# The last row tile split by columns: an early part ranked and gathered, a late part by match-replace and small matrix products

## The chip, the cores and the metric

The kernel runs on one core of a Trainium2 chip. The metric is the device time of one execution in microseconds, as the median of several runs; the kernel before takes 262.37 us (three runs, 262.02 to 262.46).

## The reference

With N = 1354 nodes, C = 64 features and k = 4, the part that matters is

```
S = lap(adj)                        # A * dinv[:, None] * dinv[None, :]
S = I + t0 * S + t1 * (S @ S)       # t = sigmoid(theta)
S = lap(S)
S = S where it is among the 4 largest of its row, else 0
y = (S @ x) @ W.T + b
out = layernorm(x + y)              # over the 64 features
```

So each output row is a sum of four rows of `x @ W.T`, each times the value of S that picked it, plus a residual, and is then normalised.

## The kernel before, in words

The 1354 rows fall into T = 11 row tiles: ten of 128 rows (m = 0 to 9) and a last one of LAST = 74 rows (m = 10). For every tile TensorE (`step`, L298) forms a 128 x 1354 (or 74 x 1354) block of the matrix product in PSUM, from high and low float32r halves of both operands: 32 matrix products for each stretch of at most 512 columns. Two PSUM sets of three banks take turns, one for even and one for odd tiles. Tiles 0 and 1 are computed while the operands are built, tiles 2 to 9 in a loop, and the last tile by column chunks (`LAST_CHUNKS`): columns 842 to 1353, then 330 to 841, then 0 to 329. Each chunk has a count of its own (`chunk_done`), so its first use needn't wait for the other chunks.

For tiles 0 to 9 ScalarE copies the block out of PSUM into one of four slots of `q` (L265), which waits for the tile that used the slot four tiles ago to be ranked, and then rounds the next operand to its high half (L271, L272). GpSimd makes the low half (`low_half`, L614 to L617, with three small operations at L594 to L597). TensorE waits for that low half before its next tile.

VectorE ranks a tile (`rank`): a product with the column scale (L520), the diagonal (L505), the eight largest values of each row (L522), their positions in the row (`locate`, L513) and the weights of the first four (L514). GpSimd then issues four indirect transfers (`gather`, L627), each fetching one 64-wide row of `x @ W.T` for each row of the tile from `y_dram`; it waits for `ranked` of the tile, and for `mixed` of the tile three before. VectorE adds the four fetched rows with their weights (`mix`, L556) and takes mean and variance (L561, L563). ScalarE takes the square root (L274, L276), VectorE the reciprocal and the normalised value (`normalise`, L568, L571), and the SP queue stores the rows (L220 for tiles 0 to 9, L223 for the last).

Every engine runs its instructions in the order written. VectorE's order is: rank two tiles, then mix the two tiles before them, and so on up to rank 8, rank 9, mix 6, mix 7; then the first chunk of the last tile (`rank_part(0)`), mix 8, mix 9, `rank_part(1)`, the normalisation of tiles 0 to 9, `rank_part(2)`, and `rank_last`, which merges the three lists of maxima (L542) and looks for positions in all 1354 columns (L513). GpSimd's order is: `low_half(i + 6)`, `gather(2i)`, `gather(2i + 1)` for i = 0 to 4, then `gather(10)`. The SP queue issues, after the broadcast of the column scale (`spread(2)`, L196), the operand loads of tiles 6 to 10 (L185).

Of the kernel before, what the change touches and what calls it, by code (L numbers as in the profile page):

```python
# [5 lines left out]
def program(nc, x, adj, adj_tail, adj_t, xw_t, theta, bias, consts, out):  # L6
# [31 lines left out]
    LAST_CHUNKS = [(N - BANK, BANK), (N - 2 * BANK, BANK), (0, N - 2 * BANK)]  # L38
# [7 lines left out]
    def rows(t):  # L46
        return 128 if t < T - 1 else LAST

    with ExitStack() as ctx:
# [39 lines left out]
        part_top = sb("part_top", [128, 8 * len(LAST_CHUNKS)])  # L89

# [16 lines left out]
        unread = picked[:, :, :, :].rearrange("p s j c -> p (s j c)").bitcast(mybir.dt.bfloat16)[:, 0:N]  # L107

# [27 lines left out]
        last_picked = [sem(f"last_picked{j}") for j in range(TOP)]  # L136
        mixed, h_stats, h_moments = sem("mixed"), sem("h_stats"), sem("h_moments")
# [18 lines left out]
        def _(sp):  # L156
# [59 lines left out]
            spread(2)  # L216
            for m in range(6, T):
                load_at(m)
# [8 lines left out]
        def _(act):  # L227
# [26 lines left out]
            for m in range(T - 1):  # L254
# [14 lines left out]
                if 4 <= m + 2 < T:  # L269
# [3 lines left out]
            act.wait_ge(h_moments, T - 1)  # L273
            nc.scalar.activation(std[:, 0:T - 1], mean_var[:, 0:T - 1, 1], ACT.Sqrt, bias=eps[:, :]).then_inc(std_ready, 1)  # L274
            act.wait_ge(h_moments, T)
            nc.scalar.activation(std[0:LAST, T - 1:T], mean_var[0:LAST, T - 1, 1:2], ACT.Sqrt,  # L276
                                 bias=eps[0:LAST, :]).then_inc(std_ready, 1)
# [57 lines left out]

        @block.vector
        def _(dve):
            nc.vector.memset(eps[:, :], EPS)
            nc.vector.memset(dot[:, :], 1.0)
            nc.vector.memset(to_rows[:, :], 0.0).then_inc(cleared, 1)  # L340
# [184 lines left out]
            def rank_part(n):  # L525
# [7 lines left out]
                if n == 0:  # L533
                    add_diagonal(m, m + 1)
                else:
                    dve.wait_ge(scaled, m + 1 + n)
                nc.vector.max(part_top[0:p, 8 * n:8 * n + 8], s).then_inc(parts, 1)

            def rank_last():
                m, p = T - 1, LAST  # L540
                dve.wait_ge(parts, len(LAST_CHUNKS))
                nc.vector.max(top[0:p, m, :], part_top[0:p, :]).then_inc(maxed, 1)  # L542
                locate(m)

            def mix(m):
# [12 lines left out]
                dve.wait_ge(mixed, TOP * (m + 1))  # L558
                if m:
                    dve.wait_ge(h_moments, m)  # L560
# [13 lines left out]
            for i in range((T - 1) // 2):  # L574
                rank(2 * i)
                rank(2 * i + 1)
                if i:
                    mix(2 * i - 2)
                    mix(2 * i - 1)
            rank_part(0)  # L580
# [139 lines left out]
```

## Time and profile before

| | before |
|---|---|
| median of 3 runs | 262.37 us (262.02 to 262.46) |
| profiled execution, first to last instruction (its span) | 258.9 us |
| median less that span | 3.5 us |
| TensorE busy | 227.2 us (88%) |
| VectorE busy | 170.6 us (66%) |
| GpSimd busy | 108.8 us (42%) |
| ScalarE busy | 61.3 us (24%) |

No time is given for the profiled execution apart from its span; the 3.5 us between the span and the median are what lies around the span, taken over from the timed runs. PE is TensorE's matrix products, PEld its weight loads, DVE VectorE, ACT ScalarE, POOL GpSimd, SP SyncE; L298 is line 298 of the kernel. "Idle before" is the time for which the engine stood still in front of an instruction, with what ended it.

### The profile page before, as it was taken

Reading aid. Unit: us, or ns where it says so; the run is one execution under the profiler, and the core shown is the slowest. Engines: PE = TensorE matmul, PEld = TensorE weight load, DVE = VectorE, ACT = ScalarE, POOL = GpSimd, SP = SyncE. Lnnn points to the kernel's source line nnn. Section 1 sums busy time; section 2 is a strip of 40 time slices with the busy share of each in tenths; the row PEclk is TensorE's granted clock in tenths of the full one; section 3 lists DMA queues with packets and bytes.
Section 4 is the critical chain, followed back from the end, with each engine's and each line's share of the span. In section 5 each row is a group of like instructions: output and inputs, shape, how many; then the busy total and the mean of one; then the engine's idle time right before and its main releaser. Section 6 shows DMA issues by size and latency. Waiting matters only on the chain.

```text
span 258.9 us, 2948 instructions
## 1 busy us (share of the span) xinstructions
PE 227.2 (88%) x1078; PEld 191.1 (74%) x1078; DVE 170.6 (66%) x320; ACT 61.3 (24%) x67; POOL 108.8 (42%) x115
## 2 busy tenths in 40 slices
PE   0599999958999999997899999999999999999400
PEld 0588888847888888886788888888888888767400
DVE  0389999983888035888189967999680270296922
ACT  2697887613002022002004400400400400200000
POOL 1122243598000042001506879798897384014071
PEclk9999999995999999999999999999999999999955
DMA  5988977875499204890360411304101001001210
GB/s 154 327 269 276 299 259 226 253 269 168 139 323 392 71 32 144 289 387 39 100 251 0 133 25 33 119 16 132 25 6 27 13 0 20 0 3 20 40 18 9
DMA packets 16058, 34.35 MB, mean 133 GB/s; under 512 B 3776, under 2 KB 10086, under 8 KB 16048
## 3 DMA queue, kind: packets, MB, share of 16 engines
q1 hardware_dynamic: 14144, 31.75, 36.4%
q0 software_dynamic: 1904, 2.49, 4.8%
q8 instruction: 4, 0.07, 0.1%
q14 instruction: 6, 0.05, 0.1%
HBM read 33.51 MB, written 0.71 MB: 132 GB/s over the span
## 4 chain that ended last, share of the span: by engine, by line
PE 38%; DVE 22%; DMA 21%; issue 10%; POOL 3%; SPq 2%; ACT 2%; POOLq 1%; DVEq 0%
PE ps L298 38%; DMA a_ring<-in_adj 16%; DVE picked L462 6%; DVE b_lo L398 4%; DMA row_vec<-vec_dram 3%; POOL picked L627 2%; DVE b_hi L398 1%; DVE b_scale L349 1%; DVE at_hi L360 1%; DMA picked<-y_dram,top_at 1%; DMA vec_dram<-in_rows 1%; DVE q L368 1%; SPq L191 1%; DVE b_hi L374 1%; POOL at_lo L614 1%
## 5 line engine op out<-in xcount | busy, mean ns | idle before, releaser
L298 PE MATMUL ps<-b_hi,at_hi 128*128 128x512 f32 (+3 forms) x396 | 105.5, 374 | 6.1 <-POOL at_hi L597 2.8
L298 PE MATMUL ps<-b_lo,at_hi 128*128 128x512 f32 (+2 forms) x330 | 90.7, 374 | 0.0
L298 PE MATMUL ps<-b_hi,at_lo 128*128 128x512 f32 (+2 forms) x330 | 89.8, 371 | 0.0
L298 PEld LDWEIGHTS ps<-b_hi,at_hi 128*128 128x128 f32 (+1 forms) x396 | 69.7, 188 | 20.2 <-issue 6.0
L298 PEld LDWEIGHTS ps<-b_lo,at_hi 128*128 128x128 f32 (+1 forms) x330 | 58.6, 188 | 10.9
L298 PEld LDWEIGHTS ps<-b_hi,at_lo 128*128 128x128 f32 (+1 forms) x330 | 58.3, 188 | 10.7
L627 POOL DMA_INDIRECT picked<-y_dram,top_at x44 | 47.2, 1073 | 37.9 <-DVE h L556 15.0
L462 DVE SCALAR_TENSOR_TENSOR picked<-a_ring,row_vec 128x1354 bf16<-128x1354 f32 (+1 forms) x22 | 34.5, 1570 | 24.3 <-DMA row_vec<-vec_dram 11.4
L614 POOL TENSOR_TENSOR at_lo<-at_raw,at_hi 128x768 fp32r<-128x768 f32 x7 | 13.6, 1937 | 68.1 <-ACT at_hi L271 68.1
L265 ACT ACTIVATE q<-ps,d 128x1354 f32<-128x1354 f32 x10 | 13.9, 1392 | 116.2 <-PE ps L298 102.7
L520 DVE TENSOR_TENSOR q<-q,row_vec 128x1354 f32<-128x1354 f32 x10 | 15.8, 1583 | 32.7 <-ACT q L265 26.3
L606 POOL TENSOR_TENSOR at_lo<-at_raw,at_hi 128x256 fp32r<-128x256 f32 x20 | 15.3, 778 | 36.5 <-DVE at_hi L360 36.5
L556 DVE SCALAR_TENSOR_TENSOR h<-picked,coef,h 128x64 f32<-128x64 f32 (+1 forms) x44 | 17.5, 398 | 13.5 <-DMA picked<-y_dram,top_at 12.4
L398 DVE SCALAR_TENSOR_TENSOR b_lo<-a_ring,b_scale,b_hi 128x1354 fp32r<-128x1354 f32 x10 | 18.5, 1851 | 0.0
L242 ACT ACTIVATE b_hi<-a_ring,b_scale 128x1354 fp32r<-128x1354 f32 x12 | 17.1, 1423 | 5.5 <-DVE b_scale L349 5.4
L231 ACT ACTIVATE b_hi<-a_ring 128x1354 fp32r<-128x1354 f32 x12 | 16.0, 1332 | 5.1 <-DMA a_ring<-in_adj 3.7
L513 DVE FIND_INDEX8 top_at<-top,q 128x8 uint32<-128x1354 f32 (+1 forms) x11 | 17.2, 1562 | 0.0
L522 DVE MAX8 top<-q 128x8 f32<-128x1354 f32 x10 | 15.7, 1572 | 0.3
L284 PE MATMUL ps<-q 64*128 64x64 f32 (+1 forms) x22 | 4.8, 412 | 9.4 <-DMA q<-in_xw_t 9.4
L284 PEld LDWEIGHTS ps<-q 64*128 64x128 f32 (+1 forms) x22 | 4.6, 320 | 9.4 <-DMA q<-in_xw_t 9.4
L617 POOL TENSOR_TENSOR at_lo<-at_raw,at_hi 128x512 fp32r<-128x512 f32 x7 | 9.0, 1291 | 0.0
L594 POOL TENSOR_SCALAR at_raw<-at_raw,const_sb 128x128 f32<-128x128 f32 (+1 forms) x9 | 8.8, 981 | 0.0
(66 smaller groups left out, 95.6 us busy)
## 6 DMA issues: line engine op xcount, KB each, us to landing
a_ring<-in_adj SPq DMA_DIRECT2D x27, 677.0 KB, 5.6
at_raw<-in_adj_t SPq DMA_DIRECT2D x7, 768.0 KB
at_raw<-in_adj_t SPq DMA_DIRECT2D x24, 128.0 KB, 4.0
row_vec<-vec_dram SPq DMA_DIRECT2D x3, 677.0 KB, 3.9
a_ring<-in_adj_tail SPq DMA_DIRECT2D x2, 677.0 KB, 4.0
picked<-y_dram,top_at POOLq DMA_INDIRECT x44, 3.2
a_ring<-in_adj SPq DMA_DIRECT2D x1, 391.4 KB
q<-in_xw_t POOLq DMA_DIRECT2D x1, 354.5 KB, 8.0
```

The costliest lines, as they stand in the source:

```text
L231: nc.scalar.activation(b_hi[:, k, :], a_ring[:, k % RING, :], ACT.Copy, accum_out=rowsum[:, k:k + 1]).then_inc(rs_ready, 1)
L242: nc.scalar.activation(b_hi[:, k, :], a_ring[:, k % RING, :], ACT.Copy, scale=b_scale[:, k:k + 1]).then_inc(bh_full, 1)
L298: mm = nc.tensor.matmul(ps[0:w, base + c:base + c + cw], left[:, b, k, 0:w], right[:, k, c:c + cw], start=(k == 0 and n == 0), stop=(k == ...
L398: nc.vector.scalar_tensor_tensor(lo, a_ring[p, k % RING, :], b_scale[p, k:k + 1], b_hi[p, k, :].bitcast(f32), ALU.mult, ALU.subtract).then ...
L462: nc.vector.scalar_tensor_tensor(unread[0:p, :], a_ring[0:p, s, :], 1.0, row_vec[0:p, :], ALU.mult, ALU.mult, accum_out=dot[0:p, t:t + 1]) ...
L513: nc.vector.max_index(top_at[0:p, m, :], top[0:p, m, :], q[0:p, m % QS, :]).then_inc(ranked, 1)
L520: nc.vector.tensor_tensor(s, s, row_vec[:, :], ALU.mult).then_inc(scaled, 1)
L522: nc.vector.max(top[:, m, :], s).then_inc(maxed, 1)
L556: nc.vector.scalar_tensor_tensor(h[0:p, m, :], picked[0:p, m % GS, j, :], coef[0:p, m, j:j + 1], h[0:p, m, :], ALU.mult, ALU.add).then_inc ...
L606: pool.tensor_tensor(at_lo[:, :, k, :], at_raw[:, :, k, :], at_hi[:, :, k, :].bitcast(f32), ALU.subtract).then_inc(*ready)
L614: pool.tensor_tensor(at_lo[:, b, 0:HEAD, :], at_raw[:, b, 0:HEAD, :], at_hi[:, b, 0:HEAD, :].bitcast(f32), ALU.subtract).then_inc(lo_head, 1)
L627: pool.indirect_dma_start(picked[0:p, m % GS, j, :], None, y_dram, bass.IndirectOffsetOnAxis(top_at[0:p, m, j:j + 1], 0)).then_inc(gathere ...
```

## The change

The columns of the last tile are computed in the order 0 to 511, 512 to 895 and 896 to 1353. The first 896 columns are ranked as soon as their two chunks are there: maxima of the two lists, positions within 896 columns, and then the four gathers, which run beside the last chunk's matrix products. For the last 458 columns no positions are looked up. VectorE compares the largest four values of the late part, in falling order, with the largest four of the early part, in rising order (`early_up`, four copies by ScalarE). Late value j is among the row's four largest just when it beats early value 3 - j, so `late * (late > early_up)` holds the late winners, and `early_up * (late <= early_up) * e` the weights of the early winners. `match_replace` writes the late block with its winners set to zero; the block minus that leaves only the winners; TensorE transposes this 74 x 512 block in four pieces into PSUM, ScalarE copies it out, and four small float32 matrix products with rows 896 to 1353 of `x @ W.T` (`y_keep`, fetched early by the SP queue) sum to 74 x 64, which VectorE adds at the end of `mix(10)`.

VectorE's order changes before that too: instead of two ranks and two mixes in turn it is one rank and one mix (rank m, mix m - 1), up to mix 5, then rank 7, mix 6, mix 7, rank 8, mix 8, rank 9. The normalisation is cut into three parts (tiles 0 to 8, 9, 10). The gathers of the last tile now name all 128 partitions (rows 74 to 127 fetch row 0 and are not used).

```diff
@@ -35,7 +35,9 @@
     CHUNKS = [(c, min(BANK, N - c)) for c in range(0, N, BANK)]
     SET = BANK * len(CHUNKS)
 
-    LAST_CHUNKS = [(N - BANK, BANK), (N - 2 * BANK, BANK), (0, N - 2 * BANK)]
+    CUT = 7 * 128
+    LAST_CHUNKS = [(0, BANK), (BANK, CUT - BANK), (CUT, N - CUT)]
+    FINAL = 4
     RING = 4
     LOADS = K + T + T - RING
     QS = 4
@@ -87,6 +89,9 @@
         std = sb("std", [128, T])
         rstd = sb("rstd", [128, T])
         part_top = sb("part_top", [128, 8 * len(LAST_CHUNKS)])
+        early_up = sb("early_up", [128, TOP])
+        beats = sb("beats", [128, TOP])
+        winners = sb("winners", [128, 8])
 
         ident = const_sb[:, 0:128]
         tail_mask = const_sb[:, DIAGS:DIAGS + 2]
@@ -105,6 +110,16 @@
         y_ps = ps[:, 2 * SET:2 * SET + T * C]
 
         unread = picked[:, :, :, :].rearrange("p s j c -> p (s j c)").bitcast(mybir.dt.bfloat16)[:, 0:N]
+
+        q_flat = q[:, :, :].rearrange("p s n -> p (s n)")
+        final_at = (T - 1) % QS * N + CUT
+        final = q_flat[0:LAST, final_at:final_at + FINAL * 128]
+        rest = a_ring[0:LAST, 0, 0:FINAL * 128]
+        weight = a_ring[0:LAST, 1, 0:FINAL * 128]
+        y_keep = a_ring[:, 2, 0:FINAL * C]
+        weight_t = a_ring[:, 3, 0:FINAL * LAST]
+        weight_t_ps = ps[:, SET:SET + FINAL * LAST]
+        final_ps = ps[0:LAST, SET + BANK:SET + BANK + C]
 
         y_dram = nc.dram_tensor("y_dram", [N, C], f32, kind="Internal").ap()
         vec_dram = [nc.dram_tensor(f"vec{i}_dram", [NPAD], f32, kind="Internal").ap() for i in range(3)]
@@ -134,6 +149,9 @@
             sem("scaled"), sem("diag_added"), sem("maxed"), sem("ranked"), sem("coef_ready"), sem("parts"))
         gathered = [sem(f"gathered{i}") for i in range(GS)]
         last_picked = [sem(f"last_picked{j}") for j in range(TOP)]
+        early_turned, compared, weighed, spread_t, weight_in, kept_in, final_done = (
+            sem("early_turned"), sem("compared"), sem("weighed"), sem("spread_t"), sem("weight_in"),
+            sem("kept_in"), sem("final_done"))
         mixed, h_stats, h_moments = sem("mixed"), sem("h_stats"), sem("h_moments")
         std_ready, rstd_ready, normed, stored = sem("std_ready"), sem("rstd_ready"), sem("normed"), sem("stored")
 
@@ -214,6 +232,11 @@
             for n in range(K + T, LOADS):
                 load_a(n)
             spread(2)
+            sp.wait_ge(y_out, 32)
+            sp.wait_ge(dots_done, 2)
+            sp.dma_start(y_keep[:, 0:(FINAL - 1) * C].rearrange("p (t c) -> p t c", c=C),
+                         y_dram[CUT:(T - 1) * 128, :].rearrange("(t p) c -> p t c", p=128)).then_inc(kept_in, 16)
+            sp.dma_start(y_keep[0:LAST, (FINAL - 1) * C:], y_dram[(T - 1) * 128:N, :]).then_inc(kept_in, 16)
             for m in range(6, T):
                 load_at(m)
             sp.wait_ge(normed, T - 1)
@@ -270,11 +293,21 @@
                     act.wait_ge(at_in[b], 16 * (m // 2))
                     nc.scalar.activation(at_hi[:, b, 0:HEAD, :], at_raw[:, b, 0:HEAD, :], ACT.Copy).then_inc(hi_head, 1)
                     nc.scalar.activation(at_hi[:, b, HEAD:K, :], at_raw[:, b, HEAD:K, :], ACT.Copy).then_inc(hi_tail, 1)
-            act.wait_ge(h_moments, T - 1)
-            nc.scalar.activation(std[:, 0:T - 1], mean_var[:, 0:T - 1, 1], ACT.Sqrt, bias=eps[:, :]).then_inc(std_ready, 1)
-            act.wait_ge(h_moments, T)
-            nc.scalar.activation(std[0:LAST, T - 1:T], mean_var[0:LAST, T - 1, 1:2], ACT.Sqrt,
-                                 bias=eps[0:LAST, :]).then_inc(std_ready, 1)
+            def deviation(lo, hi):
+                p = rows(hi - 1)
+                act.wait_ge(h_moments, hi)
+                nc.scalar.activation(std[0:p, lo:hi], mean_var[0:p, lo:hi, 1], ACT.Sqrt, bias=eps[0:p, :]
+                                     ).then_inc(std_ready, 1)
+
+            deviation(0, T - 2)
+            act.wait_ge(maxed, T)
+            for j in range(TOP):
+                nc.scalar.activation(early_up[0:LAST, j:j + 1], top[0:LAST, T - 1, TOP - 1 - j:TOP - j], ACT.Copy
+                                     ).then_inc(early_turned, 1)
+            deviation(T - 2, T - 1)
+            act.wait_ge(spread_t, 1)
+            nc.scalar.activation(weight_t, weight_t_ps, ACT.Copy).then_inc(weight_in, 1)
+            deviation(T - 1, T)
 
         @block.tensor
         def _(pe):
@@ -333,10 +366,26 @@
                     mm = step(0, LAST, k, n * BANK - c, [(c, cw)])
                 mm.then_inc(chunk_done, 1)
 
+            pe.wait_ge(weighed, 1)
+            pe.wait_ge(evacuated, T - 1)
+            for t in range(FINAL):
+                mm = nc.tensor.transpose(weight_t_ps[:, t * LAST:t * LAST + LAST],
+                                         weight[:, t * 128:t * 128 + 128], ident[0:LAST, 0:LAST])
+            mm.then_inc(spread_t, 1)
+            pe.wait_ge(weight_in, 1)
+            pe.wait_ge(kept_in, 32)
+            for t in range(FINAL):
+                n = 128 if t < FINAL - 1 else LAST
+                mm = nc.tensor.matmul(final_ps, weight_t[0:n, t * LAST:t * LAST + LAST], y_keep[0:n, t * C:t * C + C],
+                                      start=(t == 0), stop=(t == FINAL - 1))
+            mm.then_inc(final_done, 1)
+
         @block.vector
         def _(dve):
             nc.vector.memset(eps[:, :], EPS)
             nc.vector.memset(dot[:, :], 1.0)
+            nc.vector.memset(top_at[:, T - 1, :], 0)
+            nc.vector.memset(winners[:, :], 0.0)
             nc.vector.memset(to_rows[:, :], 0.0).then_inc(cleared, 1)
 
             def inverse_of(k):
@@ -522,7 +571,7 @@
                 nc.vector.max(top[:, m, :], s).then_inc(maxed, 1)
                 locate(m)
 
-            def rank_part(n):
+            def scale_part(n):
 
                 m, p = T - 1, LAST
                 c, cw = LAST_CHUNKS[n]
@@ -530,17 +579,37 @@
                 dve.wait_ge(chunk_done, n + 1)
                 nc.vector.scalar_tensor_tensor(s, ps[0:p, n * BANK:n * BANK + cw], d[0:p, m:m + 1],
                                                row_vec[0:p, c:c + cw], ALU.mult, ALU.mult).then_inc(scaled, 1)
-                if n == 0:
-                    add_diagonal(m, m + 1)
+                if n == len(LAST_CHUNKS) - 1:
+                    add_diagonal(m, T + n)
                 else:
-                    dve.wait_ge(scaled, m + 1 + n)
+                    dve.wait_ge(scaled, T + n)
                 nc.vector.max(part_top[0:p, 8 * n:8 * n + 8], s).then_inc(parts, 1)
 
-            def rank_last():
+            def rank_early():
+
                 m, p = T - 1, LAST
-                dve.wait_ge(parts, len(LAST_CHUNKS))
-                nc.vector.max(top[0:p, m, :], part_top[0:p, :]).then_inc(maxed, 1)
-                locate(m)
+                dve.wait_ge(parts, 2)
+                nc.vector.max(top[0:p, m, :], part_top[0:p, 0:16]).then_inc(maxed, 1)
+                dve.wait_ge(maxed, T)
+                nc.vector.max_index(top_at[0:p, m, :], top[0:p, m, :], q[0:p, m % QS, 0:CUT]).then_inc(ranked, 1)
+
+            def weigh_final():
+
+                m, p = T - 1, LAST
+                late = part_top[0:p, 16:16 + TOP]
+                dve.wait_ge(parts, 3)
+                dve.wait_ge(early_turned, TOP)
+                nc.vector.tensor_tensor(beats[0:p, :], late, early_up[0:p, :], ALU.is_gt).then_inc(compared, 1)
+                dve.wait_ge(compared, 1)
+                nc.vector.tensor_tensor(winners[0:p, 0:TOP], late, beats[0:p, :], ALU.mult).then_inc(compared, 1)
+                dve.wait_ge(compared, 2)
+                nc.vector.match_replace(rest, winners[0:p, :], final, 0.0).then_inc(compared, 1)
+                dve.wait_ge(compared, 3)
+                nc.vector.tensor_tensor(weight, final, rest, ALU.subtract).then_inc(weighed, 1)
+                nc.vector.tensor_tensor(beats[0:p, :], late, early_up[0:p, :], ALU.is_le).then_inc(compared, 1)
+                dve.wait_ge(compared, 4)
+                nc.vector.scalar_tensor_tensor(coef[0:p, m, :], beats[0:p, :], e[0:p, m:m + 1], early_up[0:p, :],
+                                               ALU.mult, ALU.mult).then_inc(coef_ready, 1)
 
             def mix(m):
 
@@ -556,6 +625,11 @@
                     nc.vector.scalar_tensor_tensor(h[0:p, m, :], picked[0:p, m % GS, j, :], coef[0:p, m, j:j + 1],
                                                    h[0:p, m, :], ALU.mult, ALU.add).then_inc(mixed, 1)
                 dve.wait_ge(mixed, TOP * (m + 1))
+                if m == T - 1:
+                    dve.wait_ge(final_done, 1)
+                    nc.vector.scalar_tensor_tensor(h[0:p, m, :], final_ps, e[0:p, m:m + 1], h[0:p, m, :],
+                                                   ALU.mult, ALU.add).then_inc(mixed, 1)
+                    dve.wait_ge(mixed, TOP * T + 1)
                 if m:
                     dve.wait_ge(h_moments, m)
                 nc.vector.bn_stats(stats[0:p, :], h[0:p, m, :]).then_inc(h_stats, 1)
@@ -571,21 +645,27 @@
                     nc.vector.tensor_scalar(h[0:p, m, :], h[0:p, m, :], mean_var[0:p, m, 0:1], rstd[0:p, m:m + 1],
                                             ALU.subtract, ALU.mult).then_inc(normed, 1)
 
-            for i in range((T - 1) // 2):
-                rank(2 * i)
-                rank(2 * i + 1)
-                if i:
-                    mix(2 * i - 2)
-                    mix(2 * i - 1)
-            rank_part(0)
+            for m in range(T - 4):
+                rank(m)
+                if m:
+                    mix(m - 1)
+            rank(T - 4)
+            mix(T - 5)
+            mix(T - 4)
+            rank(T - 3)
             mix(T - 3)
+            rank(T - 2)
+            nc.vector.memset(q_flat[0:LAST, final_at + N - CUT:final_at + FINAL * 128], 0.0)
+            scale_part(0)
+            normalise(0, 0, T - 2)
+            scale_part(1)
+            rank_early()
             mix(T - 2)
-            rank_part(1)
-            normalise(0, 0, T - 1)
-            rank_part(2)
-            rank_last()
+            normalise(1, T - 2, T - 1)
+            scale_part(2)
+            weigh_final()
             mix(T - 1)
-            normalise(1, T - 1, T)
+            normalise(2, T - 1, T)
 
         @block.gpsimd
         def _(pool):
@@ -619,13 +699,13 @@
                 masked_y(at_raw[:, b, Y, :], at_hi[:, b, Y, :], (lo_tail, 1), m - 1)
 
             def gather(m):
-                p = rows(m)
                 pool.wait_ge(ranked, m + 1)
                 if m >= GS:
                     pool.wait_ge(mixed, TOP * (m - GS + 1))
                 for j in range(TOP):
-                    pool.indirect_dma_start(picked[0:p, m % GS, j, :], None, y_dram,
-                                            bass.IndirectOffsetOnAxis(top_at[0:p, m, j:j + 1], 0)
+                    a = j if m < T - 1 else TOP - 1 - j
+                    pool.indirect_dma_start(picked[:, m % GS, j, :], None, y_dram,
+                                            bass.IndirectOffsetOnAxis(top_at[:, m, a:a + 1], 0)
                                             ).then_inc(gathered[m % GS] if m < T - 1 else last_picked[j], 16)
 
             pool.dma_start(q[0:C, 0:2, :].rearrange("p s n -> p (s n)")[:, 0:N + C], xw_t).then_inc(xw_in, 16)
```

## Rows read from the trace of the kernel before

**Rows 1.** Chain of waits in order of time: start us, us, what.

```profile
123.86 99.20 PE ps L298 x480
...
224.51 1.58 DVE q L520
```

**Rows 2.** Timeline, TensorE's last two products: start us, us, engine, operation.

```profile
242.18 0.46 PE L298 MATMUL ps<-b_hi,at_hi 128*74 128x330 f32 x2
```

**Rows 3.** Timeline, VectorE and GpSimd from the last chunk to the end.

```profile
241.44 2.32 DVE L571 TENSOR_SCALAR h<-h,mean_var,rstd 128x64 f32<-128x64 f32 x10
243.66 0.56 DVE L531 SCALAR_TENSOR_TENSOR q<-ps,d,row_vec 74x330 f32<-74x330 f32 x1
...
244.26 0.50 DVE L537 MAX8 part_top<-q 74x8 f32<-74x330 f32 x1
...
245.01 0.09 DVE L513 MATCH_VALUE_LOAD top_at<-top,q 74x8 f32 x1
245.09 1.56 DVE L513 FIND_INDEX8 top_at<-top,q 74x8 uint32<-74x1354 f32 x1
...
246.95 1.37 POOL L627 DMA_INDIRECT picked<-y_dram,top_at  x1 [10.47 <-DVE top_at L513]
...
255.17 0.28 DVE L556 SCALAR_TENSOR_TENSOR h<-picked,coef,h 74x64 f32<-74x64 f32 x1 [1.30 <-DMA picked<-y_dram,top_at]
255.49 0.22 DVE L561 BATCH_NORM_STATS2 stats<-h 74x6 f32<-74x64 f32 x1
```

**Rows 4.** Timeline, VectorE: the first chunk of the last tile, and mix 9.

```profile
233.06 0.71 DVE L531 SCALAR_TENSOR_TENSOR q<-ps,d,row_vec 74x512 f32<-74x512 f32 x1
233.81 0.29 DVE L505 SCALAR_TENSOR_TENSOR q<-const_sb,e,q 74x74 f32<-74x74 f32 x1
234.14 0.69 DVE L537 MAX8 part_top<-q 74x8 f32<-74x512 f32 x1
...
238.20 1.25 DVE L556 SCALAR_TENSOR_TENSOR h<-picked,coef,h 128x64 f32<-128x64 f32 x4 [1.75 <-DMA picked<-y_dram,top_at]
```

**Rows 5.** Timeline, VectorE: two small operations, the second waiting for the first.

```profile
121.14 0.17 DVE L432 TENSOR_TENSOR work<-work 128x11 f32<-128x11 f32 x1 [0.28 <-ACT work L250]
121.35 0.17 DVE L434 TENSOR_TENSOR work<-work,deg 128x11 f32<-128x11 f32 x1
```

**Rows 6.** Groups by line and form: count, busy us, mean ns, idle before.

```profile
L520 DVE TENSOR_TENSOR q<-q,row_vec 128x1354 f32<-128x1354 f32 x10 | 15.8, 1583 | 32.7 <-ACT q L265 26.3 <-DMA row_vec<-vec_dram 6.4
...
L360 DVE CAST at_hi<-at_raw 128x256 fp32r<-128x256 f32 x24 | 6.6, 284 | 0.1
...
L284 PE MATMUL ps<-q 64*128 64x64 f32 x20 | 4.5, 420 | 9.4 <-DMA q<-in_xw_t 9.4
...
L284 PEld LDWEIGHTS ps<-q 64*128 64x128 f32 x20 | 4.3, 328 | 9.4 <-DMA q<-in_xw_t 9.4
```

**Rows 7.** Timeline, TensorE's start: the float32 products and the first float32r ones.

```profile
9.36 4.78 PE L284 MATMUL ps<-q 64*128 64x64 f32 x22 [9.36 <-DMA q<-in_xw_t]
14.06 1.50 PE L298 MATMUL ps<-b_hi,at_hi 128*128 128x512 f32 x3
```

**Rows 8.** Busy time by stretch; last columns: granted clock, DMA share, GB/s.

```profile
245.00:246.00 1.00, 0.00 (x0) 0.00 (x0) 0.99 (x2) 0.00 (x0) 0.00 (x0) 0.89 1.11 217
246.00:247.00 1.00, 0.00 (x0) 0.00 (x0) 0.77 (x2) 0.00 (x0) 0.05 (x1) 0.50 0.27 53
```

**Rows 9.** Timeline, ScalarE: evacuation of tile 8, rounding of the next operand.

```profile
203.90 1.39 ACT L265 ACTIVATE q<-ps,d 128x1354 f32<-128x1354 f32 x1 [17.53 <-PE ps L298]
205.19 0.83 ACT L271 ACTIVATE at_hi<-at_raw 128x768 fp32r<-128x768 f32 x1
```

**Rows 10.** Timeline, GpSimd: tile 9's low half, first operation; last issue of gather 9.

```profile
187.34 1.85 POOL L614 TENSOR_TENSOR at_lo<-at_raw,at_hi 128x768 fp32r<-128x768 f32 x1
...
235.51 0.96 POOL L627 DMA_INDIRECT picked<-y_dram,top_at  x1 [0.30 <-issue]
```

**Rows 11.** Timeline, VectorE beside GpSimd's arithmetic: mix 2.

```profile
170.25 4.69 DVE L556 SCALAR_TENSOR_TENSOR h<-picked,coef,h 128x64 f32<-128x64 f32 x4
```

## The prediction

> **What bounds the kernel now.** I read the chain of waits first. It holds TensorE without a break for 99.2 us, from 123.86 to 223.06, then goes through ScalarE's copy of tile 9 and its ranking, then GpSimd's gathers, and ends in the last tile [rows 1]. A share of the chain doesn't tell which of these can be shortened, so I took the timeline of the last 40 us. TensorE runs on past 223.06 with the 96 products of the last tile and ends at 242.18 + 0.46 = 242.64 [rows 2]. Nothing else of the last tile could be earlier than that, so the cost to look at is the tail: 258.9 - 242.64 = 16.26 us after the last product. It is made of these pieces [rows 3]:
>
> - 1.02 us until VectorE takes up the last chunk at 243.66; it is still normalising ten tiles (the L571 row ends at 243.76).
> - 243.66 to 246.95, 3.29 us: scale, maxima, merge, and 1.56 us for positions in 1354 columns.
> - 246.95 to 255.17, 8.22 us: four gathers, one issue each 1.66 us, and the landing of the fourth. The row of the first shows 1.37 us for 74 rows; those of 128 rows take 0.96 [rows 10].
> - 255.17 to 258.9, 3.73 us: the last addition (0.32), then 3.41 us from the statistics to the end of the store.
>
> **The part before 222.9.** The same products are done at the same places, so TensorE's end stays unless something that feeds it is late. The changed order on VectorE could do that: mix m - 1 now stands between ranks, and waits for a gather that lands after its own four issues. GpSimd waits for `ranked` with its low halves queued behind. I stepped through it with 5.3 us for a rank, 1.65 for a mix (1.25 and two small ones), 5.0 for a gather's issues (4 x 1.25) and a landing 2.7 us after the last issue begins (235.51 to 238.20) [rows 4, 10]. Gather 5 then begins at about 183.6 (ranked 6 comes after mix 3), and tile 9's low half starts at 189 and ends at 194, where it started at 187.34 [rows 10]. It is due when TensorE has finished tile 8, at 203.9 [rows 9]: 10 us to spare. Rank 8 waits for mix 7 until about 208, gather 8 lands near 220 to 221, and mix 8 is done by 223, before tile 9 can be ranked at 224.5 [rows 1]. The cover is thin there (about 1.5 us), but what it would cost falls into VectorE's idle time between 230 and 242. The two `y_keep` transfers move the operand loads of tiles 6 to 10 back by two issues, about 0.8 us; ScalarE comes to round tile 6's operand only at 137, ten us later. The added clears and the other declarations run while VectorE waits. All of this: 0, with a bound below of 0 (TensorE's run has no gap to close) and above from the low half's margin: nothing up to 10 us late, then one for one.
>
> **Beside the last tile's products.** Widths sum to 1354 as before, so the last chunk ends at 242.64 again. The 19.58 us from 223.06 go by columns, 7.4 for 512 and 5.55 for 384, so the chunks end near 230.5, 236.0 and 242.6. VectorE: rank 9 to 229.8, the first chunk's scale and maxima to 231.9, nine tiles normalised to 234.3, the second chunk at 236.0 to 237.2, merge and positions in 896 columns (1.56 x 896/1354 = 1.03, with merge and load 1.3) to 238.5, mix 9 (landed at 236.9) to 240.2, its normalisation, with ScalarE's root between, to 241.2. So VectorE is free 1.4 us before the last chunk, and the 1.02 us wait goes. GpSimd starts gather 10 at 238.8; with 128 partitions an issue should take 0.95 + 0.30, so the fourth starts at 242.6 and lands at 245.3. The big store of tiles 0 to 9 (share 1.11 of the DMA engines for 1.5 us before [rows 8]) now falls at 241 to 243.6 on the third and fourth gather; I allow them 1.5 us for it, 246.8. Even so they are ready when VectorE comes to mix 10 at 246.8.
>
> **The new tail, from the last product (242.64):**
>
> 1. Signal 0.08 (an estimate; it was 0.03 behind 223.06). Scale of 458 columns: between 0.60 (330) and 0.75 (512), start to start, 0.71. Diagonal 0.33. Maxima 0.50 for 330 and 0.69 for 512 columns, so 0.64, and 0.03 for the wait behind them [rows 3, 4]. Sum 1.79.
> 2. Compare and multiply, 74 x 4, each waiting for the one before: 2 x 0.21 [rows 5] = 0.42.
> 3. `match_replace` over 512 columns: not in the trace. Its two halves should look like the position search: a load of 0.09, then a pass. The pass of 1354 takes 1.56, so 512 take 0.53 to 0.72; the nearest row, MAX8 at 512 columns, is 0.69. I take 0.81 with the load. Bounds: 0.37 if it goes at the rate of the 128x256 cast, 0.284 for 256 [rows 6], with the load and its start counted once; 1.5 if it passes twice.
> 4. Block minus rest, 512 columns: 1.583 for 1354 [rows 6] less 842 columns at 1.04 ns = 0.70. TensorE's start after it 0.10. VectorE's later compare and coefficients (0.45) are behind it and not in front.
> 5. Four float32 transposes. The nearest rows are the 22 float32 products with 64 moving columns at the start: 4.78 us, 0.217 each, one alone 0.42 and its load 0.33 [rows 6, 7]. A transposed piece moves 74 columns: 3 x 0.25 + 0.42 + 0.1 = 1.3. Bounds 0.6 (0.42 for the first and one pass of 74 columns, 0.06 at 1.2 GHz, for each other) and 3.0 (0.33 + 0.42 four times, nothing overlapping).
> 6. ScalarE's copy of 296 columns: 1.39 at 1354 and 0.83 at 768 [rows 9] give 0.96 ns a column and 0.38; with signals 0.5. Bounds 0.4 and 0.7.
> 7. Four float32 products of 64 columns: 3 x 0.217 + 0.42 = 1.07, with the signal 1.15. Bounds 0.6 and 2.6, as in 5.
> 8. Meanwhile VectorE does the coefficients and the four additions of mix 10: 246.35 + 0.45 + 4 x 0.32 = 248.1, and waits there for the product, so they are hidden; with gathers landing after 248 they would show. Addition from PSUM with signal: 0.40.
> 9. From the statistics on as before: 3.41 [rows 3].
>
> Sum: 1.79 + 0.42 + 0.81 + 0.80 + 1.3 + 0.5 + 1.15 + 0.40 + 3.41 = 10.58 us, against 16.26: 5.7 us less. The span becomes 253.2, and with the same 3.5 us around it 262.37 - 5.7 = 256.7 us.
>
> The clock: the granted clock, 1.00 while TensorE works, is 0.89 over 245 to 246 and 0.50 from 246 on, the engine idle since 242.64 [rows 8]. The transposes start at 246.5, so I expect 1.2 GHz for all eight. The rows that I price them with seem to be at 1.2 GHz too: right behind them three 512-column products take 1.50 us, 0.43 each [rows 7], twice the 0.21 or so of later ones. So half clock is in the sum. The Trainium skill ("TensorE: Matmul & The Clock Gate", What's actually happening) has the same two levels and the fall after idleness; it would turn against this change what a chain of tiny products costs, and the sum above holds it.
>
> The same page (Terms) says that transpose mode is four times faster for FP32. By it item 5 would fall to its lower bound; that is rival A.
>
> **Rivals.**
>
> A. Cheap products. If the transposes take one pass of 74 columns instead of the four that 0.217 us for 64 columns at 1.2 GHz come to (64 x 4 / 1.2 GHz = 0.213), item 5 becomes 0.6: 256.0 us. For it: nothing in this trace, where every float32 product is a common one. Against it: the same.
>
> B. The chain of small steps costs more. Nothing overlaps in items 5 and 7 (loads behind the signal, each product to its end) and `match_replace` passes twice: 10.58 + 1.7 + 1.45 + 0.7 = 14.4, 260.5 us; half of that excess, 258.6. For it: idle engines and cold pipes, where rows of busy ones give my prices. Against it: 22 such pairs in 4.78 us, also started from idle.
>
> C. Slower than before: VectorE and GpSimd in lockstep. A mix of four additions takes 1.25 us, but mix 2, beside GpSimd's arithmetic, took 4.69 [rows 11]. In the old order two ranks were always ahead of the gathers; now each rank waits behind a mix, each mix for a gather, and the gather for a rank. If every one of the four rounds from rank 4 to rank 7 lost 3.4 us in its mix and 1.5 in its rank, tile 9's low half would end at 194 + 20 = 214 instead of 194, TensorE would stand still for 10 us from 203.9, and the time would be 256.7 + 10 = 267. It decides from 10 us of delay, and makes the kernel slower from 15.7. Against it: in the old trace few mixes and one diagonal of the ten were hit, not all. The Trainium skill ("GPSIMD Engine Reference", Specifications) states that GpSimd shares its SBUF interfaces with VectorE and contends with VectorE's instructions of two SBUF inputs, which mixes are; this trace agrees (3.4 us in mix 2). By that rule alone each round would be hit where it meets a low half, which is one round in two, 10 us in all: just at the margin.
>
> D. Gathers still last. If the issue stays at 1.66 us in spite of 128 partitions, or the store holds them for 3 us, the fourth lands at 248 to 249 and the last addition moves by about 0.5: 257.2.
>
> **How the numbers follow.** My forecast with D and the small errors around it, 256.2 to 257.8: 0.55. A: 0.15. B: 0.2 (half of it under 258.6). C, in the form that loses: 0.04; a form that stalls TensorE without losing the whole gain: 0.03. No gain for a reason that I don't see: 0.03. The range 255.5 to 259.0 leaves out the worst half of B, C and the unseen. About 0.2% (0.5 us) is what a measurement of this kernel can tell from no change. Faster by more: 0.93. Within: 0.02. Slower: 0.05.
>
> **What would show it.** Last big product at 242.6 again (a gap in TensorE's run near 203 or 223 shows C); the scale of the last chunk within 0.2 us of it; the four gathers issued 1.25 apart from 238.8; `match_replace` near 0.7; TensorE's first transpose near 246.5 at clock 0.50; the last product at 249.4; VectorE idle for it, from 248.1. I am wrong if VectorE never waits there, if the transposes start after 247.5, or if anything before 223 moves.

## The result

The changed kernel takes 254.99 us (four runs, 254.10 to 255.81), the one before 262.19 beside it: ratio 0.9724, interval 0.9689 to 0.9758. That is 7.2 us less, where 5.7 were foreseen, and the time lies 0.5 us under the range. A second comparison on another chip gave 0.9781 (0.9735 to 0.9827), 5.7 us.

Two quantities help to read it. "Tail" is the time from the end of the last large product to the end of the span. "Stretch" is the time from the first product of tile 5 to that end. A time is then start of tile 5 + stretch + tail + what lies around the span. It is tile 5 by the count of [rows 1]: 480 products from 123.86 to 223.06 are five tiles of 96, so 5 to 9. The expectations below call the same place "tile 4"; tile 4 follows tile 3 without a pause.

| profile | start of tile 5 | stretch | tail | span | time |
|---|---|---|---|---|---|
| before | 123.86 | 118.78 | 16.26 | 258.9 | not given |
| changed | 123.72 | 120.28 | 10.00 | 254.0 | 255.81 |

The end of the changed kernel in its chain of waits (start us, us, what) answers to [rows 1 to 4]:

```profile
123.72 120.29 PE ps L331 x576
244.04 0.70 DVE q L580
244.76 0.30 DVE q L554
245.09 0.65 DVE part_top L586
245.76 0.17 DVE beats L602
246.14 0.76 DVE a_ring L606 x2
246.93 0.70 DVE a_ring L608
247.67 0.77 PE ps L372 x4
248.47 0.43 ACT a_ring L309
248.94 1.28 PE ps L379 x8
250.32 0.29 DVE h L630
250.63 0.23 DVE stats L635
```

The gathers and their landing are gone from it. The timeline shows them beside the last chunk, 1.25 us apart, and VectorE waiting for TensorE's sum and for nothing else:

```profile
240.27 0.95 POOL L707 DMA_INDIRECT picked<-y_dram,top_at  x1 [4.25 <-DVE top_at L594]
...
244.03 0.95 POOL L707 DMA_INDIRECT picked<-y_dram,top_at  x1 [0.30 <-issue]
...
244.04 0.69 DVE L580 SCALAR_TENSOR_TENSOR q<-ps,d,row_vec 74x458 f32<-74x458 f32 x1 [1.51 <-PE ps L331]
...
246.22 0.67 DVE L606 MATCH_REPLACE8 a_ring<-winners,q 74x512 f32<-74x512 f32 x1
...
250.32 0.28 DVE L630 SCALAR_TENSOR_TENSOR h<-ps,e,h 74x64 f32<-74x64 f32 x1 [0.90 <-PE ps L379]
```

The stretch is 1.5 us longer than before. The granted clock (third number from the right) shows why: it is 0.50, the lower of the two levels (1.2 of 2.4 GHz), over the first products of tile 5, for which TensorE had waited 3.84 us. In the profile before it had waited 2.50 us, and the clock stayed at 1.00. First the changed kernel, then the kernel before:

```profile
123.00:124.00 1.00, 0.28 (x1) 0.31 (x2) 0.81 (x2) 0.00 (x0) 1.00 (x2) 0.77 0.00 0
124.00:125.00 1.00, 1.00 (x4) 0.81 (x4) 0.00 (x0) 0.00 (x0) 1.00 (x2) 0.50 0.01 1
```

```profile
123.72 1.47 PE L331 MATMUL ps<-b_hi,at_hi 128*128 128x512 f32 x3 [3.84 <-POOL at_lo L694]
```

```profile
124.00:125.00 1.00, 1.00 (x5) 0.85 (x6) 0.00 (x0) 0.00 (x0) 1.00 (x2) 1.00 0.01 1
```

```profile
123.86 0.87 PE L298 MATMUL ps<-b_hi,at_hi 128*128 128x512 f32 x3 [2.50 <-POOL at_lo L614]
```

Nothing of the change lies ahead of that wait but two clears.

### The profile page after: what moved, and what is told of

The parts are those of the page before. It is cut to its first block, busy times and chain, and to the rows that moved or that the text cites. A ratio compares the mean times of both kernels' runs of the same rounds, so it can differ in the third digit from the quotient of the medians.

```text
span 254.0 us, 2996 instructions
## 1 busy us (share of the span) xinstructions
PE 230.0 (91%) x1090; PEld 193.4 (76%) x1090; DVE 168.9 (66%) x331; ACT 62.5 (25%) x73; POOL 107.7 (42%) x115
## 4 chain that ended last, share of the span: by engine, by line
PE 48%; DVE 21%; DMA 20%; issue 5%; SPq 2%; ACT 1%; POOL 1%; DVEq 0%
PE ps L331 47%; DMA a_ring<-in_adj 16%; DVE picked L511 6%; DVE b_lo L447 4%; DMA row_vec<-vec_dram 3%; DVE b_hi L447 2%; DVE b_scale L398 1%; DVE at_hi L409 1%; DMA vec_dram<-in_rows 1%; DVE q L417 1%; SPq L209 1%; POOL at_lo L694 1%; DVE b_hi L423 1%; ACT b_hi L265 1%; PE ps L379 1%
## 5 line engine op out<-in xcount | busy, mean ns | idle before, releaser
L331 PE MATMUL ps<-b_hi,at_hi 128*128 128x512 f32 (+4 forms) x396 | 105.7, 375 | 7.0 <-POOL at_lo L694 3.8
L331 PE MATMUL ps<-b_lo,at_hi 128*128 128x512 f32 (+3 forms) x330 | 90.7, 374 | 0.0
L331 PE MATMUL ps<-b_hi,at_lo 128*128 128x512 f32 (+3 forms) x330 | 90.3, 372 | 0.0
L625 DVE SCALAR_TENSOR_TENSOR h<-picked,coef,h 128x64 f32<-128x64 f32 (+1 forms) x44 | 13.0, 294 | 26.6 <-DMA picked<-y_dram,top_at 25.2
L447 DVE SCALAR_TENSOR_TENSOR b_lo<-a_ring,b_scale,b_hi 128x1354 fp32r<-128x1354 f32 x10 | 19.1, 1909 | 0.0
L562 DVE FIND_INDEX8 top_at<-top,q 128x8 uint32<-128x1354 f32 x10 | 15.6, 1562 | 0.0
L294 ACT ACTIVATE at_hi<-at_raw 128x768 fp32r<-128x768 f32 x7 | 5.8, 834 | 11.7 <-DMA at_raw<-in_adj_t 11.7
```

The costliest lines, as they stand in the source:

```text
L331: mm = nc.tensor.matmul(ps[0:w, base + c:base + c + cw], left[:, b, k, 0:w], right[:, k, c:c + cw], start=(k == 0 and n == 0), stop=(k == ...
L447: nc.vector.scalar_tensor_tensor(lo, a_ring[p, k % RING, :], b_scale[p, k:k + 1], b_hi[p, k, :].bitcast(f32), ALU.mult, ALU.subtract).then ...
L562: nc.vector.max_index(top_at[0:p, m, :], top[0:p, m, :], q[0:p, m % QS, :]).then_inc(ranked, 1)
```

## The experiments

Ratios are to the kernel before on the same chip. The chips differ, and single runs of one kernel scatter over 1.2 to 5.5 us, so the verdicts rest on the tail; each version but the two kernels themselves has one profile. In five profiles of the unchanged kernel before it was 16.16 to 16.28 us, in three of the changed one 9.97 to 10.05. The stretch doesn't repeat like that: it is 118.8 us or 120.0 to 121.6.

**What a time is made of.** Both kernels unchanged, and both with eight idle products (nothing reads what they give) between tile 3 and tile 4, which the expectations take for the place of TensorE's wait:

```diff
+            def keep_busy(count):
+                for _ in range(count):
+                    nc.tensor.matmul(ps[:, 7 * BANK:8 * BANK], b_hi[:, 0, 0:128], b_hi[:, 0, 0:BANK], ...)
+            tile_pair(0, 1)      # the loop's body for tiles 2 and 3
+            keep_busy(8)
+            tile_pair(1, (T - 3) // 2)
```

> The kernel before, unchanged, to see the span of each timed run. Theory (clock): in the changed kernel time less span was 1.8 us in all four runs (255.81 - 254.0, 254.1 - 252.3), so in the kernel before it is 1.8 us too; the timed runs of 262.0 to 262.5 have spans near 260.4, 1.5 us above the 258.9 of the profiled one, because TensorE's clock falls to half while it waits before tile 4 (near 120 to 124 us) in them and did not in the profiled one. Then spans come in two groups, near 258.9 and 260.5, mostly the second. Rival (surroundings): the kernel before really has 3.3 to 3.5 us around its span, the changed one 1.8; then spans are near 258.9 in all runs of 262.

> The kernel before with eight idle 128x512 products into an unused bank between tile 3 and tile 4, in TensorE's wait for GpSimd (2.5 to 3.8 us long; eight take 1.7 us). Theory (clock): the fall to half clock goes, every run comes near 260.7 us, 1.5 us under the kernel before, and TensorE's end stays at 242.6. Rival: the clock there costs nothing that counts, the time stays at 262.2, or the eight products delay tile 4 and it rises.

> The changed kernel with the same eight products. Theory (clock): its two groups of times (254.1 and 255.8) become one at 254.1, ratio to the kernel before 0.969. Rival: the two groups stay, since they come from something else.

> The changed kernel, unchanged, beside the others. Theory (clock): both groups again, spans 252.3 and 254.0, time less span 1.8. Rival: one value only on this chip, with the first four runs a matter of the chip.

Time less span was 1.75 to 1.88 us in all runs whose span is on record but four (2.0 to 2.2, all with idle products ahead of tile 4), so the rival of 3.5 us falls. The kernel before took 261.36 (260.33 to 264.99), ratio 1.0; its profile had a wait of 4.0 us, a stretch of 121.04 and a tail of 16.28. With the products the kernel before took 261.08 (ratio 1.0008), its wait 1.7 and stretch 118.76; the changed one 256.43 (0.981) beside 255.72 (0.9781) unchanged, stretches 118.81 and 118.84. But the products did not run in the wait. TensorE's timeline of the kernel before with them:

```profile
99.10 1.40 PE L298 MATMUL ps<-b_hi,at_hi 128*128 128x512 f32 x6
100.34 1.98 PE L319 MATMUL ps<-b_hi 128*128 128x512 f32 x8
102.16 0.79 PE L298 MATMUL ps<-b_hi,at_hi 128*128 128x512 f32 x3
...
120.73 1.40 PE L298 MATMUL ps<-b_hi,at_hi 128*128 128x512 f32 x6
123.86 0.86 PE L298 MATMUL ps<-b_hi,at_hi 128*128 128x512 f32 x3 [1.73 <-POOL at_lo L624]
```

They ran where TensorE had work to do, one tile ahead of the wait. From the start of ScalarE's copy of tile 3 to the end of tile 4 it took 21.59 us with them and 19.75 without, so they made tile 4 end 1.8 us later and the wait that much shorter. The time did not rise, since tile 5 starts when its low half is there. Whether they hold the clock is not shown: both unchanged kernels have profiles that kept it (waits of 2.5 and 3.3 us), and the products gave no gain in time. For it speaks one profile, the changed kernel with them: its wait of 3.35 us would have been about 5.2 without them (an estimate, 3.35 + 1.8), and in all ten profiles with a wait of 3.8 us or more the clock fell. The scatter did not go, so that expectation was wrong. There is a second source of it. Tile 5 began at 123.4, 123.9, 125.0 and 124.8 us in the four profiles. It waits for a chain of loads, VectorE's dot products and the rounding of its operand, in which the change has no part.

**The gathers' partitions.** In the kernel before, with a clear of `top_at`; the changed kernel got the reverse:

```diff
-                p = rows(m)
...
-                    pool.indirect_dma_start(picked[0:p, m % GS, j, :], None, y_dram,
-                                            bass.IndirectOffsetOnAxis(top_at[0:p, m, j:j + 1], 0)
+                    pool.indirect_dma_start(picked[:, m % GS, j, :], None, y_dram,
+                                            bass.IndirectOffsetOnAxis(top_at[:, m, j:j + 1], 0)
```

> The kernel before with one part of the change alone: the last tile's four gathers name 128 partitions (rows 74 to 127 fetch row 0, unused). Theory (issue cost hangs on the number of partitions): issues 1.25 us apart in place of 1.66 and 0.95 long in place of 1.34, landing 2.7 us after the issue begins in place of 3.2; the tail after the last TensorE product falls from 16.3 us by 1.8 to 14.5, ratio near 0.993. Rival (the issues are long because they stand on an idle engine at the end, or because of the tile): they stay 1.34 us, tail 16.3, ratio 1.0.

> The changed kernel with 74 partitions in the last tile's gathers again. Theory (in the new tail the gathers are hidden): the fourth lands near 248.4 us in the clock of the changed profile in place of 246.7, VectorE's additions of mix 10 end near 248.7 to 249.4, still ahead of TensorE's sum at 250.3; tail stays 10.0 us, ratio to the kernel before as for the changed one. Rival (D of the prediction, gathers last): tail longer by 0.3 to 1.5 us.

GpSimd's timeline of the kernel before with 128 partitions:

```profile
246.85 0.94 POOL L627 DMA_INDIRECT picked<-y_dram,top_at  x1 [10.45 <-DVE top_at L514]
248.09 0.94 POOL L627 DMA_INDIRECT picked<-y_dram,top_at  x1 [0.30 <-issue]
```

So the issue follows the partitions: the kernel before's tail fell to 14.52, ratio 0.9938 (0.9893 to 0.9983). The ratio alone, 0.6% with an interval of 0.4, would be a thin ground for that. In the changed kernel 1.34 us an issue cost nothing: tail 9.78, ratio 0.9742, and VectorE still waited for TensorE's sum (0.72 us). The 0.2 us that its tail is shorter are its transposes, 0.57 us in place of 0.76, in front of which the clock had only just begun to fall (0.97 over 245 to 246 us). Rival D is out.

**VectorE's order.** The old order in the changed kernel, mix 8 behind the first chunk:

```diff
-            for m in range(T - 4):
-                rank(m)
-                if m:
-                    mix(m - 1)
...
+            for i in range((T - 1) // 2):
+                rank(2 * i)
+                rank(2 * i + 1)
+                if i:
+                    mix(2 * i - 2)
+                    mix(2 * i - 1)
...
+            mix(T - 3)
```

> The changed kernel with VectorE's old order (two ranks, two mixes in turn up to rank 9, mix 6, mix 7; mix 8 behind the first chunk). Theory (the new order only clears VectorE ahead of the last chunk): rank of the early columns ends near 241 in place of 240 us and gather 10 starts later by about 1 to 2.5 us, VectorE comes to the last chunk about 1 us late; tail 10.0 to 11.5 us; TensorE from tile 4 to the last product 118.8 us (120 to 121 with a clock fall), as in both kernels. Rival (the order matters for TensorE, through the low halves): that stretch changes instead. Rival (order worth nothing): tail 10.0.

Ratio 0.9844, tail 11.10. VectorE took up the last chunk 1.15 us after the last product (244.70), its normalisation of tile 9 in front, as its timeline shows:

```profile
245.62 0.31 DVE L645 TENSOR_SCALAR h<-h,mean_var,rstd 128x64 f32<-128x64 f32 x1
245.85 0.69 DVE L580 SCALAR_TENSOR_TENSOR q<-ps,d,row_vec 74x458 f32<-74x458 f32 x1
```

The stretch, 121.56 behind a wait of 4.3, has its clock fall ahead of anything that the order touches. The order is worth 1.1 us of the tail.

**The price of the half clock in the tail.** Idle products behind the last chunk of the changed kernel:

```diff
+            for _ in range(14):
+                nc.tensor.matmul(ps[:, 7 * BANK:8 * BANK], b_hi[:, 0, 0:128], b_hi[:, 0, 0:BANK], ...)
             pe.wait_ge(weighed, 1)
```

> The changed kernel with 14 products of 128x512 into an unused bank behind the last chunk, which keep TensorE busy for 3.0 of the 3.67 us for which it waits for VectorE. Theory (the eight small products and transposes are paced by the half clock): granted clock 1.00 through them, the four transposes 0.77 to about 0.45 us and the eight records of the four products 1.28 to about 0.7 us; tail 10.0 to about 9.2 us. Rival (they are latency, not clock): tail 9.8 to 10.0.

TensorE's timeline of it:

```profile
247.37 0.48 PE L375 MATMUL ps<-const_sb,a_ring 74*128 74x74 f32 x4 [0.50 <-DVE a_ring L611]
248.36 0.74 PE L382 MATMUL ps<-a_ring 128*74 128x64 f32 x8 [0.51 <-ACT a_ring L309]
```

Against 0.76 and 1.27 in the changed kernel. The granted clock of the same microsecond, with the idle products and then in the changed kernel:

```profile
247.00:248.00 1.00, 0.48 (x4) 0.33 (x4) 0.89 (x4) 0.11 (x1) 0.00 (x0) 1.00 0.00 0
```

```profile
247.00:248.00 1.00, 0.33 (x3) 0.33 (x4) 0.93 (x4) 0.00 (x0) 0.00 (x0) 0.50 0.00 0
```

The tail is 9.20, as expected. The ratio, 0.9776 (0.9691 to 0.9861), doesn't show it; that profile had the long stretch, 121.43.

**The first 1.0 us.** In the kernel before:

```diff
-            normalise(0, 0, T - 1)
             rank_part(2)
             rank_last()
+            normalise(0, 0, T - 1)
```

> The kernel before with one move alone: the normalisation of tiles 0 to 9 stands behind the ranking of the last tile, in the wait for its gathers. Theory (it held VectorE off the last chunk for 1.0 us, and nothing else did): the scale of the last chunk starts within 0.1 us of the last product, tail 16.3 to 15.3 us, ratio near 0.996. Rival (the wait is hidden by something else, or the store of tiles 0 to 9, now during the gathers, holds them back): tail 16.0 or more.

Tail 15.17, 1.1 us less. The ratio, 0.9985 (0.9942 to 1.0027), doesn't show it; that profile had a stretch of 120.05. The rival in the expectation was right about one transfer: the second gather, beside the store, was added 4.46 us after its issue began, where it had been 3.12. The fourth, which counts, was not held (3.19).

**A better cut.** The changed kernel cut one tile later; then with ten idle products behind the last chunk; then with eight ahead of tile 4 too:

```diff
-    CUT = 7 * 128
+    CUT = 8 * 128
...
-    FINAL = 4
+    FINAL = 3
```

> The changed kernel with the cut at column 1024: the last chunk has 330 columns, the block 384, three transposes and three products. Theory (the tail is a chain of steps priced by columns, gathers hidden with 2 us to spare): scale, maxima, replacing and subtracting each 0.13 us shorter, one transpose (0.2) and one product (0.3) less, about 1.0 us in all; against it VectorE comes about 0.5 us late to the last chunk, since the second chunk ends only 4.8 us ahead of it and mix 9 stands between; tail 10.0 to about 9.4 us. Rival (gathers become last, they start 2.3 us later): last addition of mix 10 after TensorE's sum, tail 9.8 to 10.5.

> The same with ten 128x512 products into an unused bank behind the last chunk. Theory: transposes and products at full clock, 0.5 us less again, unless VectorE's additions of mix 10 now end later; tail near 8.9 us. Rival (mix 10 ends last, since the fourth gather lands about 4.7 us after the last product): tail stays at 9.3 to 9.4.

> Cut at 1024, busy products behind the last chunk, and eight of them between tile 3 and tile 4. Theory: tail as in the cut-1024 kernel with busy products (near 8.9 us), and from tile 4 to the last product 118.8 us in nearly all runs where others have 120 to 121.4 in part of them; fastest of all kernels, ratio near 0.969 to 0.972. Rival (the clock before tile 4 falls in spite of the eight): that stretch 120 us or more in the profile, ratio as for the cut-1024 kernel.

Tails 9.63, 9.60 and 9.57; ratios 0.9781 (0.9707 to 0.9856), 0.9746 (0.9675 to 0.9818) and 0.9745 (0.9681 to 0.981). The steps became shorter as expected, but the rival was right from there on. In the first, the fourth gather's addition ended at 250.15, TensorE's sum at 250.13, so nothing was left to gain by a faster TensorE. With the full clock TensorE's sum is ready at 247.88 in the last of the three, and VectorE waits for the fourth gather until 248.22 (timeline, GpSimd, TensorE, VectorE):

```profile
244.88 0.94 POOL L718 DMA_INDIRECT picked<-y_dram,top_at  x1 [0.30 <-issue]
...
247.27 0.61 PE L390 MATMUL ps<-a_ring 128*74 128x64 f32 x6 [0.44 <-ACT a_ring L309]
...
248.22 0.28 DVE L636 SCALAR_TENSOR_TENSOR h<-picked,coef,h 74x64 f32<-74x64 f32 x1 [0.46 <-DMA picked<-y_dram,top_at]
```

Its stretch was 118.78 behind a wait of 1.05. None of the three is shown faster than the changed kernel; by tail the version cut at 896 with busy products, 9.20, is the best.

**Single profiles**, to settle what makes the kernel before's runs differ:

> The kernel before, one look. Time = start of tile 4 + stretch to the last product + tail 16.3 + 1.8. Theory (clock): a run near 262 has a stretch of 120 to 121 us, one near 260.5 has 118.8. Rival (loads): the stretch is 118.8 in both, and tile 4 starts near 125 us in place of 123.4 to 123.9.

> The changed kernel, one look. Tail 10.0 us whatever the time is; what differs from 255.8 and 254.1 is the start of tile 4 and the stretch, 118.8 us without a clock fall and 120 to 121 with one.

(the second and third of the kernel before had the first one's expectation)

```
kernel   time    start   wait  stretch  tail
before   263.99  124.45  4.4   121.51   16.24
before   259.14  122.37  0.8   118.77   16.16
before   262.90  124.31  5.1   120.55   16.24
changed  256.26  123.84  5.1   120.61   10.05
```

Both theories hold a part: 2.7 of the 4.9 us between the first two are clock, 2.1 the start of tile 5. Over all 18 profiles, the ten with a wait of 3.8 us or more ahead of tile 5 have stretches of 120.05 to 121.56, the five with 2.5 or less 118.76 to 118.82, and of three with 3.3 two have 118.8 and one 121.43. Whether the clock falls goes with the length of that wait, and this is set by when tile 4 ends (118.6 to 121.6 us without idle products) and when tile 5's operand comes; why these move from run to run was not tried.

## Why the prediction was right and wrong

The mechanism was right: the gathers left the path, and the tail fell by 6.26 us where 5.68 were foreseen. The step that failed is the conversion, "with the same 3.5 us around it", and with it "the last chunk ends at 242.64 again" taken for every execution. Around the span lie 1.8 us, not 3.5. The profiled execution of the kernel before was one without a clock fall, at 258.9 + 1.8 = 260.7 us (an estimate), and the median of 262.37 stood for executions that were longer ahead of the tail. I took the difference between the two for a constant of the surroundings. It is the scatter of the part ahead of the tail, for which the sum and the range have no term. The prediction allows 0.5 us for what a measurement can tell from no change; the unchanged kernel before alone gave 259.35 to 264.83 us on one chip.

A difference of medians could have hidden that, if the executions of both kernels had been alike ahead of the tail. They were not. Less 1.8 us and less the tail, the last product ended near 244.1 us in the kernel before's median and near 243.2 in the changed one's (estimates; 242.3, 242.4, 244.0 and 244.0 in its four runs). So the miss comes apart as 256.7 - 0.2 (the kernel before's median beside it) - 0.6 (tail) - 0.9 (ahead of the tail) = 255.0. The tail alone would have given 256.1, inside the range. The 0.9 were not shown to be the change's: on the second chip the same estimate, by the ratio there, gives 0.5 us the other way. There the changed kernel's median of 255.72 would have been in the range, as are two of the four runs here. That the median fell below is in part luck of the runs, and the range was too narrow for them.

In the profiled run the account closes too: 256.7 - 1.7 (around) + 1.36 (last product at 244.00, not 242.64) - 0.58 (tail) = 255.8.

Step by step, in the changed profile:

- *Before 222.9: 0.* Right for the order: tile 9's low half began at 187.02, not 189, and mix 8 was done at 221.4. Mixes 1 and 3, beside GpSimd's arithmetic, took 1.44 and 1.45, so rival C's delay did not come; all 44 additions took 13.0 us where they had 17.5. What moved the end of TensorE is the wait ahead of tile 5. The prediction says that TensorE's run has no gap to close and doesn't look ahead of it: the 99.2 us of [rows 1] begin behind a wait of 2.5. Its own sign of being wrong, "if anything before 223 moves", was met: tile 9 ended 1.3 us later than in the profile before.
- *Beside the last tile's products.* VectorE stood idle 1.51 us ahead of the last chunk (1.4 foreseen). The gathers started 1.25 us apart, 3.73 ahead of the last product's end (3.84 foreseen).
- *Items 1 to 4:* 1.76, 0.38, 0.79, 0.74 against 1.79, 0.42, 0.81, 0.80. `match_replace` was priced rightly, like a position search: a load of 0.09 and a pass of 0.67.
- *Item 5, transposes:* 0.80 with the signal, not 1.3. That is nearer to rival A's 0.6. Four transposes are four records, each faster than I took a float32 product to be.
- *Item 7, products:* 1.38, not 1.15. I had misread [rows 6, 7]: the loop at L284 makes T = 11 products, and its 22 records are two for each. So are the eight records of L379. A float32 product of 64 columns cost two records of 0.217 us there with 128 weight columns, and two of 0.16 here with 74.
- *Items 6, 8, 9:* 0.47, 0.31, 3.37 against 0.5, 0.40, 3.41. VectorE waited 0.90 us for the sum.
- *Clock:* 0.50 from 247 us on, as foreseen; it costs 0.8 us of the tail, as the products behind the last chunk showed. The Trainium skill ("TensorE: Matmul & The Clock Gate", Terms) says that transpose mode is four times faster for FP32. No run here shows that factor: a transpose is one record where a product is two, and at the full clock four transposes took 0.48 us and four products 0.74, with other widths.

By the one-part runs, 6.3 us come apart so: the move of the normalisation is worth 1.1 us in the kernel before and the gathers' partitions 1.7, together 2.8. The other 3.4 are left over for the split itself, which was not run alone. The parts don't simply add: in the changed kernel the partitions are worth nothing, since the gathers are hidden.

## What to carry to other kernels

Before a sum made on one profile is turned into a time, find out which kind of execution the profile was: split it at a point that the change doesn't touch, and take what lies around the span from a run that gives both. When instructions are put into a wait, look in the trace whether they ran there. A transfer whose input needs only a part of the data can start with that part, if the rest is merged by something short; then what is late next is the merging chain, eight steps of 0.3 to 1.8 us here, and worth pricing one by one. Count an operation's records against the code before pricing by them.

## What the hardware did that was not expected

- An indirect transfer of 74 partitions took 1.34 us to issue, and the addition that waits for it started 3.1 to 3.3 us after the issue began. For one of 128 partitions it was 0.94 and 2.8 to 3.0, so naming more partitions was faster: 1.7 us for four in a row.
- Fourteen idle products in the wait behind the last chunk (3.3 us of them) delayed nothing: TensorE still stood idle for 0.50 us behind them. The granted clock was 1.00 through the tail's small products, where it was 0.50 without them.
- The same dense stretch of products cost 1.3 to 2.8 us more in the ten profiles in which TensorE had stood still for 3.8 to 5.1 us ahead of it, and 2.7 us more in one of three with 3.3.
